# Attention and a mixture of experts in one kernel: 20 experts' weights held in place of 16, and most of their loads issued inside the last batch's attention

**Profiler page.** The page is one execution under the profiler, slowest core; times in us unless marked ns, Lnnn a source line. Parts: engine busy times, 40 slices in busy tenths (PEclk is TensorE's granted clock), DMA queues, the critical chain, the costliest instruction groups (busy, mean ns, idle before and its releaser), DMA issues.

```text
span 577.4 us, 8970 instructions
## 1 busy us (share of the span) xinstructions
PE 487.2 (84%) x2980; PEld 364.4 (63%) x2980; DVE 354.4 (61%) x1052; ACT 261.8 (45%) x484; POOL 195.9 (34%) x276
## 2 busy tenths in 40 slices
PE   1999989898998999899899989999898988899000
PEld 1866656686666778666688866677685655577000
DVE  6587737587777748777774787658622333344096
ACT  3536752366684036668411757831322434344012
POOL 6102320112234611233551122364072445466233
PEclk9999999999999989999997999999899999999555
DMA  8960000000001210000111000010996799975654
GB/s 294 360 220 1 2 1 1 1 1 0 1 2 60 78 37 0 0 0 0 45 52 36 2 0 1 1 35 13 271 305 198 183 262 258 237 112 82 150 171 146
DMA packets 38660, 52.25 MB, mean 90 GB/s; under 512 B 4295, under 2 KB 29677, under 8 KB 38496
## 3 DMA queue, kind: packets, MB, share of 16 engines
q1 hardware_dynamic: 30944, 43.27, 24.1%
q0 software_dynamic: 7680, 8.53, 8.0%
HBM read 32.25 MB, written 24.12 MB: 98 GB/s over the span
## 4 chain that ended last, share of the span: by engine, by line
PE 30%; DMA 16%; issue 15%; DVE 11%; POOL 8%; ACT 2%; DVEq 0%; POOLq 0%; SPq 0%; ACTq 0%
DMA acc_dram<-act_sb,tok 13%; POOL slots_dram L431 7%; PE ps L516 5%; PE ps L560 5%; PE ps L586 5%; PE ps L611 3%; PE ps L600 3%; PE ps L639 2%; PE ps L562 2%; DMA slots_dram<-xn,slot 2%; DVE stats L1049 2%; PE ps L644 1%; PE ps L745 1%; PE ps L572 1%; DMA OT<-acc_dram 1%
## 5 line engine op out<-in xcount | busy, mean ns | idle before, releaser
L1184 DVE TENSOR_REDUCE mx<-ps 128x4 f32<-128x1024 f32 (+2 forms) x96 | 95.6, 1041 | 23.2 <-PE ps L562 22.3
L453 POOL TENSOR_SCALAR_AFFINE_SELECT probs<-probs 128x256 f32<-128x256 f32 x128 | 50.7, 408 | 143.8 <-ACT probs L895 129.3
L431 POOL DMA_INDIRECT slots_dram<-xn,slot x64 | 63.1, 986 | 37.5 <-issue 18.9
L480 POOL DMA_INDIRECT acc_dram<-act_sb,tok x32 | 49.6, 1550 | 51.5 <-DMA acc_dram<-act_sb,tok 34.7
L895 ACT ACTIVATE probs<-ps 128x896 f32<-128x896 f32 x64 | 57.5, 917 | 13.4 <-PE ps L586 11.2
L560 PE MATMUL ps<-KTe,QT 128*128 128x256 f32 (+3 forms) x128 | 46.3, 369 | 0.7 <-ACT KTo L874 0.6
L560 PE MATMUL ps<-KTo,QT 128*128 128x256 f32 (+3 forms) x128 | 45.6, 363 | 0.0
L562 PE MATMUL ps<-tri_b,ident_b 128*128 128x128 bf16 (+2 forms) x176 | 44.8, 254 | 0.0
L985 ACT ACTIVATE act_sb<-ps,wn_sb 128x128 f32<-128x128 f32 x64 | 19.9, 363 | 43.8 <-PE ps L774 43.8
L600 PE MATMUL ps<-probs,V 128*32 128x128 f32 (+3 forms) x512 | 38.6, 436 | 1.3 <-POOL probs L453 1.3
L442 POOL CAST qs<-qs 128x256 fp32r<-128x256 f32 x16 | 6.8, 425 | 96.9 <-DVE ks L1149 96.9
(11 more groups left out here) (177 smaller groups left out, 1118.3 us busy)
## 6 DMA issues: line engine op xcount, KB each, us to landing
wgu_sb<-in_wgu SPq DMA_DIRECT2D x28, 352.0 KB, 5.0
slots_dram<-probs SPq DMA_DIRECT2D x1, 4352.0 KB, 20.4
OT<-slots_dram SPq DMA_DIRECT2D x32, 136.0 KB, 3.0
wd_sb<-in_wd SPq DMA_DIRECT2D x18, 192.0 KB, 5.2
probs<-in_wd SPq DMA_DIRECT2D x14, 192.0 KB, 8.4
acc_dram<-probs SPq DMA_DIRECT2D x1, 2176.0 KB, 24.0
acc_dram<-probs SPq DMA_DIRECT2D x4, 512.0 KB, 3.1
probs<-acc_dram SPq DMA_DIRECT2D x4, 512.0 KB, 7.0
```

The costliest lines, as they stand in the source:

```text
L431: nc.gpsimd.indirect_dma_start(slots_dram, bass.IndirectOffsetOnAxis(ap=slot[:, t, k:k + 1].bitcast(u32), axis=0), xn[:, t, :], None, boun ...
L453: last = nc.gpsimd.affine_select(out=v, in_=v, compare_op=ALU.is_ge, fill=nothing, base=0, pattern=[[0, 2], [1, P]], channel_multiplier=-1)
L480: nc.gpsimd.indirect_dma_start(acc_dram[r % 2], bass.IndirectOffsetOnAxis(ap=tok[:, r:r + 1], axis=0), y[:, r, :], None, compute_op=ALU.ad ...
L1184: v.tensor_reduce(mx[:, t, 4 * c + heads[0]:4 * c + heads[0] + n], z, AX, ALU.max).then_inc(drained[ph.slot("max", c, i)], 1)
```

**Old kernel.**

| what | before |
|---|---|
| time, median of 3 (lowest, highest) | 579.94 us (576.77, 583.76) |
| profiled execution: its time, its span | 579.12 us, 577.4 us |
| busy: PE, DVE, ACT, POOL | 84%, 61%, 45%, 34% |
| 16 dispatches of batch 2's rows, first and last start | 378.0, 397.3 us |
| 16 dispatches of batch 3's rows, first and last start | 418.2, 437.5 us |
| 32 additions to the accumulators, first and last start | 450.5, 538.0 us |
| loads: gate and up of one expert, down of one expert | 352 KB, 192 KB |
| longest share by line in the chain that ended last | DMA acc_dram<-act_sb,tok 13% |

**Computes.**

```python
x = x + layernorm(attention(layernorm(x)))   # x: 4 x 512 x 256, 16 heads of 16, causal
x = x + layernorm(ffn(layernorm(x)))

def ffn(inp):                                # E, K, F = 32, 4, 176; CAP = 128; FS = 704
    x = w_norm * inp * rsqrt(mean(inp * inp) + EPS)
    w_topk, sel = top_k(softmax(x @ w_router), K)
    # each token goes to K experts; an expert takes at most CAP rows: buf is (E, CAP, 256)
    g = einsum("ech,ehf->ecf", buf, w_gate)
    u = einsum("ech,ehf->ecf", buf, w_up)
    y = einsum("ecf,efh->ech", silu(g) * u, w_down)
    out = zeros.at[tok].add(y[sorted_e, pos] * w_topk)      # rows go back to their tokens
    sh = sigmoid(x @ w_shared_gate) * (silu(x @ sw_gate) * (x @ sw_up) @ sw_down)
    return inp + out + sh
```

**Modification.** The weights of 20 experts are held. `qs`, `ks` and `wqkv` are allocated with the attention's other temporary buffers, so that gate and up of experts 0 to 9 lie over them; gate and up of experts 10 to 19, and down of 0 to 9, lie over `QT` and `KT`; down of 10 to 19 lies over `probs[1]`. The first ten gate and up loads are issued once the last key transposition of the last batch is done, the next ones (down 0 to 9, gate and up 10 to 19) after its last scores, and down of 10 to 19 after its output projection and the store of the shared expert's result. In the expert stage `NW`, now 20, also sets which expert's weights are loaded next.

```diff
-        qs = sb("qs", [P, 2, PAIRS, P], f32r)
-        ks = sb("ks", [P, 2, PAIRS, P], f32r)
...
+        qs = early("qs", [P, 2, PAIRS, P], f32r)
+        ks = early("ks", [P, 2, PAIRS, P], f32r)
         wqkv_sb = [early(f"wqkv_{part}", [P, KH, 3 * H], f32r) for part in ("high", "low")]
         QT = early("QT", [P, PAIRS, S], f32r)
         KT = [early("KTe", [P, PAIRS, S], f32r), early("KTo", [P, PAIRS, S], f32r)]
...
         attention.close()
-        NW = 16
-        wgu_at = [sb(f"wgu_sb{n}", [P, KH * 2 * F])[:, :] for n in range(NW - 2)]
-        wd_at = [sb(f"wd_sb{n}", [FHP, 2 * H])[:, :] for n in range(NW - 7)]
-        wgu_at += [probs[1][:, n * KH * 2 * F:(n + 1) * KH * 2 * F] for n in range(2)]
-        wd_at += [probs[1][0:FHP, 2 * KH * 2 * F + n * 2 * H:2 * KH * 2 * F + (n + 1) * 2 * H] for n in range(7)]
+        NW = 20
+        GU, FREE_FIRST = KH * 2 * F, 2 * 2 * PAIRS * P + 2 * KH * 3 * H
+        FREE_THEN = 3 * PAIRS * S
+        half = NW // 2
+        assert half * GU <= FREE_FIRST and half * (GU + 2 * H) <= FREE_THEN
+        weights = sb("weights", [P, FREE_FIRST + FREE_THEN])
+        wgu_at = [weights[:, o:o + GU] for o in [n * GU for n in range(half)] + [FREE_FIRST + n * GU for n in range(half)]]
+        wd_at = [weights[0:FHP, o:o + 2 * H] for o in [FREE_FIRST + half * GU + n * 2 * H for n in range(half)]]
+        wd_at += [probs[1][0:FHP, n * 2 * H:(n + 1) * 2 * H] for n in range(half)]
...
             with sp.Fori(1, B - 1) as b:
                 store_base(Phase("full", b), b)
+            wait_filled(sp, Phase("end"), "kT", TB - 1, 1)
+            for e in range(NW // 2):
+                load_gate_up(e)
+            wait_filled(sp, Phase("end"), "sT", GROUPS - 1, 5)
+            for e in range(NW // 2):
+                load_down(e)
+                load_gate_up(NW // 2 + e)
+            wait_filled(sp, Phase("end"), "proj", 1)
             store_base(Phase("end"), B - 1)
-            wait_filled(sp, Phase("end"), "proj", 1)
-            for e in range(NW):
-                load_gate_up(e)
+            for e in range(NW // 2, NW):
                 load_down(e)
             sp.wait_ge(dispatched, B * TB * TOPK * 16)
```

**Effect.** New time over old: 0.9926, so faster.

| what | before | changed |
|---|---|---|
| time, median of 20 (lowest, highest) | 581.03 us (575.90, 585.23) | 575.89 us (573.11, 580.77) |
| ratio, 95% interval | | 0.9926 [0.9898, 0.9955] |
| span of the profiled execution | 577.4 us | 573.0 us |
| first dispatch of batch 2's rows | 378.02 us | 375.24 us |
| last dispatch of batch 3's rows | 437.46 us | 434.65 us |

By the ratio the kernel became 0.74% faster, about 4.3 us, with an interval from 2.6 to 5.9 us.

The account below looks back on a forecast made before the run. The prediction took the expert stage to be bound by additions to two DRAM accumulators, slowed while loads fill the DMA engines. It summed 579.9 - 3.2 (four fewer loads) - 0.6 (last dispatch without loads) = 576.1 us, range 571.5 to 581.0.

Parts of the forecast that it names:

- two small gains: Whole kernel: 3.2 us from four experts going at the faster pace, 0.6 us from a last dispatch without loads.
- a chain of additions to the accumulators in DRAM: Expert stage: each addition waits for the one before on its accumulator; loads fill the DMA engines, share 1.02, afterwards 0.68.
- that term: Expert stage: 12 instead of 16 loads, so four experts go at 2.50 instead of 3.31 us, 3.2 us less.
- the pace of the free chain of additions: Expert stage after the loads stop: four experts in 10.00 us, 2.50 us each, with the additions setting the time.
- the chain stays what it is: Expert stage: the chain is unchanged, so the 2.2 MB that leave give back no more than 3.2 us.
- the two bursts in the last batch's attention: 3.6 MB behind the last key transposition, 5.6 MB behind the last scores; DMA engines nearly idle, no load waited for.
- case for the other side: Last batch's attention: bursts delay instruction fetches or batch 2's rows by some 8 us, ending at 584 us; over 1% slower 0.07.
- a faster landing of the last dispatched rows: In front of the expert stage: landing took 2.13 us without loads, 2.81 with them; about 0.6 us less.

**Why the prediction was right.**

The prediction summed two small gains to 3.8 us and gave 576.1 us; the kernel took 575.89 us, and the ratio says 4.3 us less, from 2.6 to 5.9. Both gains are there and have the causes that it named, but that the time agrees within 0.2 us is luck: the traces give the two parts 1.6 to 3.0 us in all, and the sum started from 579.94 us, the median of three executions, where twenty gave 581.03 us.

**The main cause: four weight loads fewer in the expert stage.** The prediction read the stage as a chain of additions to the accumulators in DRAM that slows down while the DMA engines are full with weight loads. That was right. With 16 loads in the stage, first to last addition took 87.5, 88.7 and 88.4 us in three traces of two kernels; with 12 it took 84.8 to 86.6 us in four traces of three kernels; with none 76.95 us. Leaving the last four loads out of the unchanged kernel, and changing nothing else, made it faster by 0.6% (ratio 0.9938, interval 0.9901 to 0.9975), with a stage of 85.55 us. Landing itself shows it; the time from issue to landing of the 32 additions, in the kernel before and in the changed one with all loads left out of the stage:

```profile
DMA to landing us min/median/max: 3.7/4.7/6.3
```

```profile
DMA to landing us min/median/max: 3.7/3.8/4.5
```

Under the loads TensorE idles, and not because weights come late: in the kernel before, its waits from the first addition to 505 us are for the rows of later experts,

```profile
PEld ps L774 <- DMA OT<-slots_dram: 12.9, 13, 2.3
...
PE ps L774 <- DMA OT<-slots_dram: 7.9, 9, 1.9
```

(us in total, times, longest), and none is for weights. By the program a buffer of rows is filled again only once an earlier expert's addition has landed. Without loads in the stage these two waits are 0.6 and 0.2 us.

The Trainium skill, "DMA: Bandwidth & Descriptors", section "Queues, rings and completion order", says that each DMA engine goes in turn through the queues that have work for it, a packet at a time. By that an addition from GpSimd's queue shares every engine with the loads of SyncE's queue; the two medians, 4.7 and 3.8 us, agree with that, though they do not show how the queues take turns.

**The size of that term was too large.** The prediction counted four experts at 3.31 us that become experts at 2.50 us, 3.2 us in all. The means of the traces are 88.2 us with 16 loads and 85.9 us with 12: 2.3 us, and that is rather too much, since two of the three stages with 16 loads had 10 us at a granted clock of 0.83. The cleanest pair, the unchanged kernel with and without its last four loads, both at a clock of 1.00 from 450 to 520 us, gives 87.46 - 85.55 = 1.9 us; the changed kernel's own two stages at that clock, 86.48 and 86.59 us, are only 0.9 to 1.0 us under the first. So the term is about 1 to 2.3 us, with few traces behind it. The 3.31 us came from four of the 17 gaps under loads; all 17, from 450.51 to 504.64 us, average 3.18 us, which alone makes it 4 x (3.18 - 2.50) = 2.7 us. Over all loads the price of one is (88.2 - 76.95) / 16 = 0.70 us.

**What lies under the loads is TensorE, not the additions.** The prediction took 2.50 us for an expert as the pace of the free chain of additions. It is TensorE's: two transpositions, gate and up, the transposition of the hidden rows and down take about 2.49 us for an expert. The additions alone could go faster, by an estimate at (3.8 + 0.75) / 2 = 2.3 us, from their landing without loads and the 0.75 us from a landing to the next start, two experts in each such piece. With no load in the stage TensorE was busy for 10.00 of every 10 us from 490 to 520 us, and the 31 gaps took 76.95 us, against 31 x 2.49 = 77.2. In the changed kernel this shows from 489 us on. The number was right, because TensorE already set the pace in the tail of the kernel before (busy for 10.00 of 10 us from 511 to 521 us); the name that the prediction gave it was wrong, and so was its step that the chain stays what it is.

**The early loads are free where they lie now.** The prediction said that the two bursts in the last batch's attention hold up nothing. From the last key transposition to the first dispatch of batch 2's rows it takes 49.4 us in all eight traces, with the first burst and the start of the second in it (four traces) or without (four). From that dispatch to the last one of batch 3, the stretch with the rest of the second burst, it took 59.4 us in both traces of the changed kernel, and 59.4 to 60.7 us in the other six, with that burst or without. The three that took over 60 us had a granted clock of 0.83 from 400 to 420 us, the other five 0.91. The prediction's case for the other side, some 8 us lost because the bursts hold up instruction fetches or rows, is refuted.

**The gain in front of the expert stage was 0.5 to 1.0 us and is capped.** The prediction expected 0.6 us from a faster landing of the last dispatched rows; from the last dispatch to the first addition it is now 12.44 us in place of 13.05 and 13.46 (12.98 with the last four loads left out). But it is no longer the landing that ends last. The chain now runs through the shared expert's down products, VectorE's sum behind them and eight matmuls whose result nobody reads, and the stretch was 12.43 or 12.44 us in all four traces with early loads. By this chain a still faster landing would bring nothing; no run tried one.

**Holding 20 without moving the loads would have lost time.** With the same 20 buffers and all their loads behind the last batch's shared down projection the kernel was 1.0% slower than before (ratio 1.0103, interval 1.0063 to 1.0144). The last dispatched rows then landed after 6.91 us in place of 2.81, TensorE idled, its granted clock was 0.50 from 444 to 450 us, and the first addition came 19.39 us behind the last dispatch. The prediction did not speak of this. With the loads issued early and only 16 experts held, the ratio was 0.9970 (interval 0.9937 to 1.0003): the place of the loads makes no large gain by itself, but it is what lets their number count.

**What stays open.** The two parts come to 2.3 + 0.7 = 3.0 us by the means, to 2.6 us by the cleanest pair and to 1.6 us by the stages of the first trace before and of the changed kernel (the second part is from the last dispatch to the first addition: 13.16 us in the mean of the three traces of the old program, with its last loads or without, against 12.44 us); the ratio's interval begins at 2.6 us. The two traces first compared differ by 2.8 us more before any moved load is issued, by a granted clock of 0.83 in place of 1.00 from 300 to 320 us. That dip was in all three traces in which the buffers lie in SBUF as before, and in one of the five in which they lie as in the changed kernel (the one without loads in the stage). Whether the layout has to do with it, or chance alone, eight traces do not tell, and no run tried it by itself. The executions with a mean granted clock of 0.958 or more leave most of the clock out of the comparison: there the kernel before took 576.5 to 578.3 us (seven, on two chips) and the changed one 573.1 to 576.2 us (eleven), with medians of 577.1 and 574.0 us. The 3.1 us between them are at the upper end of what the two parts give.

**What to carry to other kernels.**

Price a load that runs beside a chain of dependent small DMAs by what it adds to the chain, not by its bytes: measure the stage with the loads and without them, and see which engine is the floor once they are gone. Buffers that let loads leave a crowded stage paid here only with the loads issued in a stretch where the DMA engines were nearly idle; issued just before the stage they delayed a DMA that everything waited for, and TensorE, idle meanwhile, paid again with its clock. Before adding up small gains, count all gaps of a kind, not the handiest four, and look at the granted clock in each trace before taking its difference.

**What the runs showed that was not expected.**

- The time of one and the same kernel goes with the mean granted clock. Of the 20 executions of the changed kernel, the 11 with a clock of 0.958 or more took 573.1 to 576.2 us, and the six with 0.952 or less 576.3 to 580.8 us. This scatter is as large as the effect, so a single pair of traces can't size it unless both had the same clock in the stretch compared: 2.8 of the 4.4 us between the first pair lay in a stretch that the change's loads can't reach.
- Ten loads of 352 KB issued at once (DMA share 0.83 from 330 to 340 us, 298 GB/s) ran beside the attention without moving the stretch by more than 0.05 us; TensorE was busy for 9.32 of these 10 us, as it was in the kernel of 20 late loads, whose DMA share there was 0.00.
